# Self-attention maxima in single banks: three one-bank slots for two pair slots, and a fourth bank for the scores

## The chip, the cores and the metric

The kernel runs on one core of one Trainium2 chip. The metric is the device time of one execution in microseconds (us). TensorE (PE) does the matmuls and writes PSUM, whose 8 banks hold 512 fp32 values in each of 128 partitions; VectorE (DVE) and ScalarE (ACT) read it.

## The reference

A decoder layer on 2048 tokens of width 256: self-attention, cross-attention over 1601 keys, a quantised feed-forward network, with a layer norm after each. Only the self-attention matters here. It has 16 heads of width 16, 8 that look back and 8 that look ahead, with a linear bias:

```python
scores = jnp.einsum('bhqd,bhkd->bhqk', q, k) * (1.0 / np.sqrt(hd)) + bias[None]
attn = jax.nn.softmax(scores, axis=-1)
out = jnp.einsum('bhqk,bhkd->bhqd', attn, v)
```

## The kernel before

`attend_self` takes the heads in G = 4 groups of GH = 4, and the queries of a group in 4 chunks of 512. (Heads that look ahead run on reversed tokens, so all are causal.) The scores are computed twice. The first time, queries lie on the partitions, so that DVE can take each query's maximum: these are the *maxima* (`fill` with "max", L548 to 566, and the reduction at L513), in blocks of up to 512 keys. The chunk's maxima are then reduced (L517), scaled (L520), transposed by PE ("shift", L569), copied (L525) and written by DMA into a row of the query operand, so that the second product already has the maximum taken off. The second time, keys lie on the partitions: the *scores* (L605), of which ACT takes the exponential straight from PSUM (L494). The *weighing* (`weigh`, L587) multiplies the exponentials of a set, 4 heads by 128 keys, with the values into one output bank, which ACT copies (L486) and PE transposes ("out", L574) for DVE's division (L531, L534).

A head's operand has 64 rows. The heads of a group lie by turns on rows 0 to 63 and 64 to 127 (a *half*, j % 2), and two matmuls on different halves run side by side. `last_half` passes on which half ran last, so that a pair's order of halves begins with the other one. Blocks on the diagonal get two small mask matmuls per head (L564, L610).

The order on PE is written out ahead: `self_plan` lists the score tiles (their work is the width plus 220), places the stream of maxima, shifts and outputs evenly along the work, 0.46 of a group ahead of its scores, and `interleave` says after which tile each item is issued. In a set PE does scores 0, 1 and 2, then weighs the set before, then score 3; a tile's items come right behind it. Ahead of the first score stand 0.3 of the first group's maxima, and behind the last maximum 0.46 of a group of scores has none.

PSUM: three score banks, one output bank, and two slots of two banks each for the items. An item n waits until DVE has used item n - 2, a score until ACT has read the score three before it.

Of the kernel before, what the change touches and what calls it, by code (L numbers as in the profile page):

```python
# [20 lines left out]
ALU = mybir.AluOpType  # L21
AX = mybir.AxisListType.X

P = 128
BANK = 512
# [8 lines left out]
G, GH = 4, 4  # L34
# [4 lines left out]
HALF = 64  # L39
# [317 lines left out]
def max_items(g, c):  # L357

    out = []
    for t in range(CT):  # L360
        keys = P * (CT * c + t + 1)
        for j in range(0, GH, 2):
            for i in range(-(-keys // BANK)):
                out.append(("max", g, c, t, j, BANK * i, min(BANK, keys - BANK * i), i))
    return out

# [27 lines left out]
def attend_self(nc, d, m):  # L394
# [6 lines left out]
    sets = [key[:3] for key, _ in tiles if key[3] == 0]  # L401
    set_of = {key: i for i, key in enumerate(sets)}
    sets_until = lambda g, c: set_of[g, c, CT * (c + 1) - 1] + 1
    SRING, RING, SETS = 3, 2, 3
    with ExitStack() as ctx:
        sb = lambda name, shape, dt: ctx.enter_context(nc.sbuf_tensor(name, shape, dt))
        sem = lambda name: ctx.enter_context(nc.semaphore(name))
# [2 lines left out]
        mx = [sb(f"mx{c}", [P, GH, CT, c + 1], F32) for c in range(NCH)]  # L410
# [10 lines left out]
        aux_used = sem("aux_used")  # L421
# [6 lines left out]
        v_ready = sem("v_ready")  # L428

        s_ps = lambda n: m.psum[:, n % SRING, :]  # L430
        o_ps = m.psum[:, 3, :]
        pair = lambda n: m.psum[:, 4 + 2 * (n % RING):6 + 2 * (n % RING), :]
        aux = lambda n: m.psum[:, 4 + 2 * (n % RING), :]

        with nc.Block() as block:
            @block.sync
# [63 lines left out]
            @block.vector  # L500
            def _(dve):
                for c in range(NCH):
                    nc.vector.memset(mx[c][:], -3.0e38).then_inc(mx_preset, 1)
                dve.wait_ge(mx_preset, NCH)
                outs = 0
                for n, it in items:
                    bank = aux(n)
                    dve.wait_ge(aux_ready, n + 1)
                    g, c = it[1], it[2]
                    s = NCH * g + c  # L510
                    if it[0] == "max":
                        _, _, _, t, j, k0, keys, i = it
                        nc.vector.tensor_reduce(mx[c][:, j:j + 2, t, i], pair(n)[:, :, 0:keys], AX,  # L513
                                                ALU.max).then_inc(aux_used, 1)
                        if number["shift", g, c] == number[it] + 1 or it == max_items(g, c)[-1]:
                            dve.wait_ge(aux_used, n + 1)
                            nc.vector.tensor_reduce(mred[:, s % 2], mx[c][:], AX, ALU.max).then_inc(reduced, 1)  # L517
                            dve.wait_ge(reduced, s + 1)

                            nc.vector.tensor_scalar(shift[:, s % 2], mred[:, s % 2], -1.0 / SELF_ONE, None,  # L520
                                                    ALU.mult).then_inc(shift_ready, 1)
                    elif it[0] == "shift":
                        if s >= 2:
                            dve.wait_ge(shift_in, 32 * (s - 1))
                        nc.vector.tensor_copy(shift_T[:, s % 2, :], bank[0:GH * CT, 0:P // 2].bitcast(F16)).then_inc(aux_used, 1)  # L525
                    else:

                        o = bank.rearrange("p (t j w) -> p t j w", t=CT, j=GH)
                        r = recip[:, outs % 2]
                        outs += 1  # L530
                        nc.vector.reciprocal(r, o[:, :, :, HD]).then_inc(inverse, 1)  # L531
                        dve.wait_ge(inverse, outs)
                        cols = slice(GH * HD * g, GH * HD * g + GH * HD)
                        nc.vector.tensor_tensor(  # L534
                            m.attn[:, CT * c:CT * c + CT, cols].rearrange("p t (j d) -> p t j d", j=GH),
                            o[:, :, :, 0:HD], r.unsqueeze(3).to_broadcast([P, CT, GH, HD]), ALU.mult).then_inc(aux_used, 1)

            @block.tensor
            def _(pe):
                def fill(n, it, last_half):  # L540


                    bank = aux(n)
                    g, c = it[1], it[2]
                    s = NCH * g + c
                    if n >= RING:
                        pe.wait_ge(aux_used, n - RING + 1)
                    if it[0] == "max":  # L548
                        _, _, _, t, j, k0, keys, i = it
                        if (c, t, j, i) == (0, 0, 0, 0):  # L550
                            pe.wait_ge(m.group_in, group_loaded(g + 1))
                        q = CH * c + P * t
                        halves = (1, 0) if last_half == 0 else (0, 1)
                        for h in halves:
                            rows = slice(HALF * h, HALF * h + HALF)
                            last = nc.tensor.matmul(pair(n)[:, h, 0:keys], m.Q4[rows, g % 2, j // 2, q:q + P],  # L556
                                                    m.K4[rows, g % 2, j // 2, k0:k0 + keys], start=True, stop=True)
                        if k0 + keys == P * (CT * c + t + 1):

                            at = keys - P  # L560
                            for i, cut in enumerate((0, HALF)):
                                for h in halves:
                                    rows = slice(HALF * h, HALF * h + HALF)
                                    last = nc.tensor.matmul(pair(n)[:, h, at + cut:keys], big_half[rows, i, :],  # L564
                                                            half_qk[rows, i, cut:], start=False, stop=True,
                                                            skip_group_check=True)
                    elif it[0] == "shift":
                        pe.wait_ge(shift_ready, s + 1)
                        last = nc.tensor.transpose(bank[0:GH * CT, 0:P // 2].bitcast(F16),  # L569
                                                   shift[:, s % 2].rearrange("p j t -> p (j t)"), m.ident16)  # L570
                    else:
                        pe.wait_ge(o_copied, s + 1)
                        for t in range(CT):
                            last = nc.tensor.transpose(bank[:, P * t:P * t + P], o_sb[:, s % 2, P * t:P * t + P], m.ident)  # L574
                    last.then_inc(aux_ready, 1)
                    return halves[1] if it[0] == "max" else None

                def weigh(g, c, kt):

# [6 lines left out]
                    for j in range(GH):  # L586
# [4 lines left out]

                big_half, half_kq, half_qk = (x.rearrange("p (i c) -> p i c", i=2)
                                              for x in (m.big_half, m.half_kq, m.half_qk))
                last_half = None
                for x in head:
                    last_half = fill(*x, last_half)
                for n, (key, _) in enumerate(tiles):
                    g, c, kt, j = key
                    q0 = max(0, P * kt - CH * c)
                    if kt == 0 and j == 0:  # L600
                        pe.wait_ge(shift_in, 32 * (NCH * g + c + 1))
                    if n >= SRING:
                        pe.wait_ge(exp_done, n - SRING + 1)
                    rows = slice(HALF * (j % 2), HALF * (j % 2) + HALF)
                    last = nc.tensor.matmul(s_ps(n)[:, q0:], m.K4[rows, g % 2, j // 2, P * kt:P * kt + P],  # L605
                                            m.Q4[rows, g % 2, j // 2, CH * c + q0:CH * c + CH], start=True, stop=True)
                    if kt >= CT * c:

                        for i, width in enumerate((HALF, P)):
                            last = nc.tensor.matmul(s_ps(n)[:, q0:q0 + width], big_half[rows, i, :],  # L610
                                                    half_kq[rows, i, 0:width], start=False, stop=True,
                                                    skip_group_check=True)
                    last.then_inc(s_ready, 1)
                    last_half = j % 2
                    for x in after[key]:
                        last_half = fill(*x, last_half)
                    i = set_of[key[:3]]
                    if j == 2 and i:
                        weigh(*sets[i - 1])
                        last_half = None  # L620
                weigh(*sets[-1])
                for x in tail:
                    last_half = fill(*x, last_half)

# [1305 lines left out]
```

## Time and profile before

| | us |
|---|---|
| median of 3 runs | 1501.64 (1501.53 to 1502.53) |
| the profiled execution | 1504.01 |
| its span, first to last instruction | 1502.2 |
| self-attention, first maximum to last weighing | 58.7 to about 509 |

PE, DVE, ACT and POOL are busy 80%, 68%, 48% and 39% of the span, but the stages differ; so the stage of the change is read by itself. In a timeline, a row merges instructions of one kind that stand close together: its start, how long they take in all, and their count.

### The profile page before, as it was taken

Reading aid. Unit: us, or ns where it says so; the run is one execution under the profiler, and the core shown is the slowest. Engines: PE = TensorE matmul, PEld = TensorE weight load, DVE = VectorE, ACT = ScalarE, POOL = GpSimd, SP = SyncE. Lnnn points to the kernel's source line nnn. Section 1 sums busy time; section 2 is a strip of 40 time slices with the busy share of each in tenths; the row PEclk is TensorE's granted clock in tenths of the full one; section 3 lists DMA queues with packets and bytes.
Section 4 is the critical chain, followed back from the end, with each engine's and each line's share of the span. In section 5 each row is a group of like instructions: output and inputs, shape, how many; then the busy total and the mean of one; then the engine's idle time right before and its main releaser. Section 6 shows DMA issues by size and latency. Waiting matters only on the chain. (4 is left out here: it accounts for less than half of the span.)

```text
span 1502.2 us, 24093 instructions
## 1 busy us (share of the span) xinstructions
PE 1197.3 (80%) x9170; PEld 588.8 (39%) x9170; DVE 1017.9 (68%) x2067; ACT 718.9 (48%) x1430; POOL 582.8 (39%) x287
## 2 busy tenths in 40 slices
PE   6778899898898778889899999898989991574134
PEld 3422333333332455344444444444444431461023
DVE  6698788788883284667475757575756415886787
ACT  3145677777777531133344444444444552218732
POOL 8000000000000040056666676767675893505734
PEclk9779999999999967899999999999999995786566
DMA  3700020020000331611304040404040006300001
GB/s 102 187 17 1 2 46 2 2 46 1 2 2 1 129 112 45 155 21 57 77 13 120 14 120 14 120 14 120 14 109 25 11 13 208 120 1 1 0 0 57
DMA packets 36378, 78.84 MB, mean 52 GB/s; under 512 B 6242, under 2 KB 16515, under 8 KB 35879
## 3 DMA queue, kind: packets, MB, share of 16 engines
q1 hardware_dynamic: 36070, 77.03, 18.7%
q8 instruction: 73, 1.20, 0.3%
q0 software_dynamic: 192, 0.27, 0.3%
q14 instruction: 43, 0.34, 0.1%
HBM read 49.09 MB, written 28.18 MB: 51 GB/s over the span
## 5 line engine op out<-in xcount | busy, mean ns | idle before, releaser
L1111 POOL TENSOR_TENSOR total<-total,xprobs 128x1410 f32<-128x1410 f32 (+12 forms) x160 | 397.3, 2483 | 240.9 <-ACT xprobs L1159 236.4
L1159 ACT ACTIVATE xprobs<-psum 128x193 f32<-128x193 f32 (+5 forms) x560 | 222.7, 428 | 342.2 <-PE psum L1313 190.3
L494 ACT ACTIVATE probs<-psum 128x512 f32<-128x512 f32 (+3 forms) x640 | 296.7, 537 | 149.6 <-PE psum L610 83.5
L513 DVE TENSOR_REDUCE mx<-psum 128x2 f32<-128x1024 f32 (+3 forms) x320 | 324.2, 1060 | 56.8 <-PE psum L556 33.1
L1199 DVE CUSTOM_DVE_ANT_0 xjunk<-psum,contraction_rows 128x512 f16<-128x512 f32 (+3 forms) x448 | 239.5, 584 | 89.3 <-PE psum L1263 52.2
L1290 PE MATMUL psum<-xprobs,v_st 128*64 128x193 f32 (+5 forms) x1120 | 183.4, 443 | 7.6 <-ACT xprobs L1159 7.3
L605 PE MATMUL psum<-contraction_rows 64*128 64x512 f16 (+3 forms) x640 | 171.8, 356 | 17.2 <-ACT probs L494 13.1
L1258 PE MATMUL psum<-KHL,QHH 128*128 128x512 f16 (+3 forms) x448 | 147.7, 350 | 26.2 <-DMA KM<-xdense_qk 15.9
L1308 PE MATMUL psum<-QHH,KHL 128*128 128x193 f16 (+5 forms) x560 | 166.2, 303 | 2.9 <-ACT xprobs L1159 2.4
L556 PE MATMUL psum<-contraction_rows 64*128 64x512 f16 (+3 forms) x640 | 145.5, 367 | 26.6 <-DVE mx L513 23.6
L1309 PE MATMUL psum<-contraction_rows,KM 128*128 128x193 f16 (+5 forms) x560 | 165.1, 299 | 0.0
L587 PE MATMUL psum<-probs,v_stage 128*32 128x512 f32 (+3 forms) x1280 | 152.7, 549 | 0.4 <-ACT probs L494 0.4
L475 POOL COPY v_stage<-v_all 128x256 f32<-128x256 f32 x16 | 6.2, 398 | 372.4 <-PE psum L587 347.4
L605 PEld LDWEIGHTS psum<-contraction_rows 64*128 64x128 f16 x640 | 48.0, 94 | 175.7 <-ACT probs L494 161.3
L1290 PEld LDWEIGHTS psum<-xprobs,v_st 128*64 128x64 f32 (+1 forms) x1120 | 67.2, 137 | 95.5 <-issue 67.4
L1308 PEld LDWEIGHTS psum<-QHH,KHL 128*128 128x128 f16 (+1 forms) x560 | 55.0, 98 | 83.8 <-issue 48.3
L114 PE MATMUL psum<-contraction_rows 128*128 128x128 f16 (+3 forms) x816 | 80.1, 252 | 2.3 <-DVE xmx L1199 1.5
L1221 DVE TENSOR_TENSOR psum<-psum,xrecip 128x512 f32<-128x512 f32 (+2 forms) x32 | 18.7, 583 | 83.6 <-ACT xrecip L1147 83.6
L1258 PEld LDWEIGHTS psum<-KHL,QHH 128*128 128x128 f16 (+1 forms) x448 | 45.0, 101 | 72.0 <-issue 19.3
L114 PEld LDWEIGHTS psum<-contraction_rows 128*128 128x128 f16 (+1 forms) x816 | 53.0, 101 | 29.6 <-DVE xmx L1199 6.1
L1185 DVE CAST xdense<-psum 128x512 f16<-128x512 f32 (+1 forms) x48 | 27.5, 574 | 54.2 <-PE psum L114 54.1
L1309 PEld LDWEIGHTS psum<-contraction_rows,KM 128*128 128x128 f16 (+1 forms) x560 | 55.6, 99 | 19.9
(189 smaller groups left out, 1704.0 us busy)
## 6 DMA issues: line engine op xcount, KB each, us to landing
xdense_qk<-xdense SPq DMA_DIRECT2D x32, 400.2 KB, 4.1
QHH<-xdense_qk SPq DMA_DIRECT2D x16, 400.2 KB, 7.1
KHL<-xdense_qk SPq DMA_DIRECT2D x16, 400.2 KB, 7.1
contraction_rows<-dense_qk SPq DMA_DIRECT2D x48, 128.0 KB
at<-att_x SPq DMA_DIRECT2D x3, 2048.0 KB, 8.5
att_x<-att SPq DMA_DIRECT2D x8, 448.0 KB, 2.5
contraction_rows<-xdense_qk SPq DMA_DIRECT2D x8, 400.2 KB, 10.1
KM<-xdense_qk SPq DMA_DIRECT2D x8, 400.2 KB, 11.5
```

The costliest lines, as they stand in the source:

```text
L494: nc.scalar.activation(probs[:, i % SETS, j, q0:], s_ps(n)[:, q0:], ACT.Exp, scale=1.0 / SELF_ONE).then_inc(exp_done, 1)
L513: nc.vector.tensor_reduce(mx[c][:, j:j + 2, t, i], pair(n)[:, :, 0:keys], AX, ALU.max).then_inc(aux_used, 1)
L556: last = nc.tensor.matmul(pair(n)[:, h, 0:keys], m.Q4[rows, g % 2, j // 2, q:q + P], m.K4[rows, g % 2, j // 2, k0:k0 + keys], start=True, ...
L587: last = nc.tensor.matmul(o_ps[32 * j:32 * j + 32, q0:], m.v_stage[:, kt, j, :], probs[:, i % SETS, j, q0:], start=(kt == 0), stop=True, s ...
L605: last = nc.tensor.matmul(s_ps(n)[:, q0:], m.K4[rows, g % 2, j // 2, P * kt:P * kt + P], m.Q4[rows, g % 2, j // 2, CH * c + q0:CH * c + CH ...
L1111: nc.gpsimd.tensor_tensor(total[0:rows, c, :, q0:n], total[0:rows, c, :, q0:n], probs[0:rows, i % SETS, :, q0:n], ALU.add).then_inc(sum_do ...
L1159: nc.scalar.activation(probs[0:rows, i % SETS, h, lo:hi], s_ps(n)[0:rows, 0:hi - lo], ACT.Exp, scale=1.0 / XONE).then_inc(exp_done, 1)
L1199: nc.vector.tensor_tensor_reduce(out=junk[0:rows, n % RING, 0:keys], in0=bank[0:rows, 0:keys], in1=m.key_add[0:rows, k0:k0 + keys], scale= ...
L1258: last = nc.tensor.matmul(bank[0:rows, 0:keys], m.QHH[:, side, h, P * t:P * t + rows], m.KHL[:, side, h, k0:k0 + keys], start=True, stop=True)
L1290: last = nc.tensor.matmul(o_ps[XD * h:XD * h + XD, lo:hi], v_st[0:rows, p % 2, kt, XD * h:XD * h + XD], probs[0:rows, i % SETS, h, lo:hi], ...
L1308: nc.tensor.matmul(out, m.KHL[:, par, h, keys], m.QHH[:, par, h, cols], start=True, stop=True)
L1309: last = nc.tensor.matmul(out, m.KM[:, par, h, keys], m.QL[:, par, h, cols], start=False, stop=True, skip_group_check=True)
```

## The change

Each item of maxima becomes one head in one bank instead of two heads in two banks, so there are twice as many. They are ordered block by block with the four heads inside, where the blocks of a pair came together before. The items share three slots of one bank instead of two of two, and the scores get the bank that this frees, four instead of three. DVE reduces one bank an instruction. PE's fill writes one half, and its choice of the order of halves goes.

```diff
-        for j in range(0, GH, 2):
-            for i in range(-(-keys // BANK)):
+        for i in range(-(-keys // BANK)):
+            for j in range(GH):
                 out.append(("max", g, c, t, j, BANK * i, min(BANK, keys - BANK * i), i))
...
-    SRING, RING, SETS = 3, 2, 3
+    SRING, RING, SETS = 4, 3, 3
...
-        o_ps = m.psum[:, 3, :]
-        pair = lambda n: m.psum[:, 4 + 2 * (n % RING):6 + 2 * (n % RING), :]
-        aux = lambda n: m.psum[:, 4 + 2 * (n % RING), :]
+        o_ps = m.psum[:, 4, :]
+        aux = lambda n: m.psum[:, 5 + n % RING, :]
...
-                        nc.vector.tensor_reduce(mx[c][:, j:j + 2, t, i], pair(n)[:, :, 0:keys], AX,
-                                                ALU.max).then_inc(aux_used, 1)
+                        nc.vector.reduce_max(mx[c][:, j, t, i:i + 1], bank[:, 0:keys], AX).then_inc(aux_used, 1)
...
-                        halves = (1, 0) if last_half == 0 else (0, 1)
-                        for h in halves:
-                            rows = slice(HALF * h, HALF * h + HALF)
-                            last = nc.tensor.matmul(pair(n)[:, h, 0:keys], m.Q4[rows, g % 2, j // 2, q:q + P],
-                                                    m.K4[rows, g % 2, j // 2, k0:k0 + keys], start=True, stop=True)
+                        rows = slice(HALF * (j % 2), HALF * (j % 2) + HALF)
+                        last = nc.tensor.matmul(bank[:, 0:keys], m.Q4[rows, g % 2, j // 2, q:q + P],
+                                                m.K4[rows, g % 2, j // 2, k0:k0 + keys], start=True, stop=True)
                         if k0 + keys == P * (CT * c + t + 1):
...
                             for i, cut in enumerate((0, HALF)):
-                                for h in halves:
-                                    rows = slice(HALF * h, HALF * h + HALF)
-                                    last = nc.tensor.matmul(pair(n)[:, h, at + cut:keys], big_half[rows, i, :],
-                                                            half_qk[rows, i, cut:], start=False, stop=True,
-                                                            skip_group_check=True)
+                                last = nc.tensor.matmul(bank[:, at + cut:keys], big_half[rows, i, :],
+                                                        half_qk[rows, i, cut:], start=False, stop=True,
+                                                        skip_group_check=True)
```

The remaining lines of the diff take `last_half` out of `fill` and its calls.

## Rows read from the trace of the kernel before

**Rows 1.** Busy time of each engine by stretch; columns as the header says.

```profile
core 0: us, PE busy (x) PEld busy (x) DVE busy (x) ACT busy (x) POOL busy (x), PEclk, DMA share, GB/s
58.70:84.00 25.30, 13.51 (x107) 5.17 (x106) 22.66 (x30) 0.00 (x0) 0.98 (x3) 0.51 0.62 150
...
323.20:426.30 103.10, 92.79 (x918) 34.68 (x916) 85.71 (x100) 75.78 (x165) 1.60 (x4) 1.00 0.01 2
...
464.20:509.40 45.20, 35.92 (x297) 11.17 (x294) 1.29 (x5) 36.15 (x79) 0.00 (x0) 1.00 0.01 1
```

**Rows 2.** Waits, 323.2 to 426.3 us: who for whom, us, times, longest.

```profile
PEld psum L605 <- ACT probs L494: 39.2, 70, 0.8
ACT probs L494 <- PE psum L605: 15.8, 28, 1.3
ACT probs L494 <- PE psum L610: 10.8, 15, 1.0
DVE mx L513 <- PE psum L556: 8.6, 17, 1.0
PEld psum L556 <- DVE mx L513: 6.6, 12, 0.8
DVE mx L513 <- PE psum L564: 6.5, 13, 1.1
...
PEld psum L569 <- DVE mx L513: 3.1, 4, 1.3
```

**Rows 3.** Timeline of all engines in the tail.

```profile
start us, us, engine line op out<-in xcount [idle before <-releaser]
...
484.93 2.07 ACT L494 ACTIVATE probs<-psum 128x512 f32<-128x512 f32 x4 [0.33 <-PE psum L605]
...
485.58 0.39 PE L605 MATMUL psum<-contraction_rows 64*128 64x512 f16 x1 [0.47 <-ACT probs L494]
...
485.90 1.06 PE L587 MATMUL psum<-probs,v_stage 128*32 128x512 f32 x8
486.89 0.25 PEld L605 LDWEIGHTS psum<-contraction_rows 64*128 64x128 f16 x3 [0.84 <-ACT probs L494]
486.90 0.60 PE L605 MATMUL psum<-contraction_rows 64*128 64x512 f16 x3
487.32 2.06 ACT L494 ACTIVATE probs<-psum 128x512 f32<-128x512 f32 x4 [0.32 <-PE psum L605]
```

**Rows 4.** Timeline of PE in one group: weighings, first and last of 41, some between.

```profile
323.53 1.06 PE L587 MATMUL psum<-probs,v_stage 128*32 128x512 f32 x8
326.06 1.06 PE L587 MATMUL psum<-probs,v_stage 128*32 128x512 f32 x8
...
345.36 1.06 PE L587 MATMUL psum<-probs,v_stage 128*32 128x512 f32 x8
348.60 1.06 PE L587 MATMUL psum<-probs,v_stage 128*32 128x512 f32 x8
351.20 1.06 PE L587 MATMUL psum<-probs,v_stage 128*32 128x512 f32 x8
353.59 1.06 PE L587 MATMUL psum<-probs,v_stage 128*32 128x512 f32 x8
356.92 1.06 PE L587 MATMUL psum<-probs,v_stage 128*32 128x512 f32 x8
...
426.63 0.64 PE L587 MATMUL psum<-probs,v_stage 128*32 128x512 f32 x4
```

**Rows 5.** Groups of instructions by form, 58 to 515 us: busy us, mean ns.

```profile
L513 DVE TENSOR_REDUCE mx<-psum 128x2 f32<-128x1024 f32 x224 | 265.8, 1221 | 36.8 <-PE psum L556 33.1 <-PE psum L564 2.5
...
L513 DVE TENSOR_REDUCE mx<-psum 128x2 f32<-128x512 f32 x32 | 21.9, 688 | 8.0 <-PE psum L564 7.8
...
L513 DVE TENSOR_REDUCE mx<-psum 128x2 f32<-128x256 f32 x32 | 13.3, 419 | 6.1 <-PE psum L564 5.9
```

**Rows 6.** Timeline of DVE: reductions back to back.

```profile
332.71 3.49 DVE L513 TENSOR_REDUCE mx<-psum 128x2 f32<-128x1024 f32 x3 [0.90 <-PE psum L556]
336.62 2.96 DVE L513 TENSOR_REDUCE mx<-psum 128x2 f32<-128x512 f32 x3 [0.42 <-PE psum L564]
```

**Rows 7.** Timeline of all engines around a shift.

```profile
320.60 1.23 DVE L513 TENSOR_REDUCE mx<-psum 128x2 f32<-128x1024 f32 x1
...
322.42 0.22 PE L569 MATMUL psum<-c,shift 128*16 128x128 f16 x1 [0.33 <-DVE shift L520]
...
322.79 0.38 PE L556 MATMUL psum<-contraction_rows 64*128 64x512 f16 x2
...
323.01 0.59 PE L556 MATMUL psum<-contraction_rows 64*128 64x512 f16 x2
...
323.21 3.82 DVE L513 TENSOR_REDUCE mx<-psum 128x2 f32<-128x1024 f32 x4 [0.33 <-PE psum L556]
```

**Rows 8.** Timeline of all engines around an early shift.

```profile
113.01 0.09 PEld L569 LDWEIGHTS psum<-c,shift 128*16 128x16 f16 x1 [1.98 <-DVE mx L513]
...
113.77 1.71 PE L587 MATMUL psum<-probs,v_stage 128*32 128x512 f32 x8
```

**Rows 9.** Busy time of each engine by stretch, behind that shift.

```profile
115.00:120.00 5.00, 4.81 (x56) 2.17 (x54) 2.86 (x4) 2.48 (x8) 0.00 (x0) 0.75 0.02 4
```

More of the change, by code:

```diff
@@ L539, in _, with fill @@
             def _(pe):
-                def fill(n, it, last_half):
+                def fill(n, it):
                     bank = aux(n)
@@ L575, in fill @@
                     last.then_inc(aux_ready, 1)
-                    return halves[1] if it[0] == "max" else None
                 def weigh(g, c, kt):
@@ L593, in _ @@
                                               for x in (m.big_half, m.half_kq, m.half_qk))
-                last_half = None
                 for x in head:
-                    last_half = fill(*x, last_half)
+                    fill(*x)
                 for n, (key, _) in enumerate(tiles):
@@ L613, in _ @@
                     last.then_inc(s_ready, 1)
-                    last_half = j % 2
                     for x in after[key]:
-                        last_half = fill(*x, last_half)
+                        fill(*x)
                     i = set_of[key[:3]]
@@ L619, in _ @@
                         weigh(*sets[i - 1])
-                        last_half = None
                 weigh(*sets[-1])
                 for x in tail:
-                    last_half = fill(*x, last_half)
+                    fill(*x)
 class Norm:
```

## The prediction

> **What bounds the kernel now.** I read the windows by stage first. The self-attention stage runs from 58.7 to 509.4 us and is the only one that the diff touches; what follows hangs on it in a row, so a microsecond won or lost here is one of the total. The stage has a head (maxima only, to 84), a start, three alike groups of 103.1 us, and a tail of 45.2 us without maxima [rows 1]. In a group no engine is full: PE is busy 92.8 of 103.1, DVE 85.7, ACT 75.8. So I read the waits next: the score matmul waits for ACT (39.2 us, but this counts weighings in which PE worked), ACT for scores (15.8 + 10.8), DVE for maxima (8.6 + 6.5), PE for DVE (6.6) [rows 2]. All three wait on each other through PE, which works in a fixed order: s3, s0, s1, s2, weigh, with fills of maxima in between. So the unit to count is a *stretch*, from the start of one weighing to the start of the next.
>
> The tail shows the bare loop, 2.39 us [rows 3]: the exponential of score 3 ends at 485.53 (0.60 after its start), which frees the bank for score 2 at 485.58; the weighing follows at 485.90, score 3 at 486.89 (0.99 on), its exponential at 487.32 (0.43 on). So 0.60 + 0.05 + 0.32 + 0.99 + 0.43 = 2.39.
>
> In a group [rows 4] a stretch with two pair fills takes 2.39 to 2.53 (323.53 to 326.06, 351.20 to 353.59) and one with three 3.2 to 3.4 (345.36 to 348.60, 353.59 to 356.92). From 323.53 to 426.63 there are 40: 24 full ones take 64.4 us (18 with at most two pairs, mean 2.52, and 6 with three, mean 3.18), 8 behind or ahead of narrow weighings 14.5, 4 with an output transpose 12.9, 4 with a shift 11.3.
>
> **The fourth score bank.** Score 2 then waits for the exponential of the earlier score 2, long done. It leaves the loop; the weighing waits for exponential 3 itself, at an equal 0.05: 0.60 + 0.05 + 0.99 + 0.43 = 2.07 [rows 3]. ACT allows it: four exponentials end 2.07 after the first begins. Tail: some 13 full stretches at -0.32 and 5 narrow ones at about -0.3 give **-5.7 us**.
>
> **Reductions cut in two.** A pair of full banks takes 1.221, one of half the columns 0.688 [rows 5]. Back to back, three full pairs take 3.49, so the step is (3.49 - 1.22) / 2 = 1.135; a half, a pair and a pair take 2.96, so the half's step is 2.96 - 1.22 - 1.135 = 0.605 [rows 6]. Each split thus costs DVE 2 x 0.60 - 1.135 = 0.07 back to back and at most 2 x 0.688 - 1.221 = 0.155 where nothing overlaps. I take 0.07 (rows 6 are this very instruction). 80 pairs a group: +5.4 on 85.7 busy.
> The page "VectorE: DVE Perf Modes" of the Trainium skill (section on the errata of trn2) gives a PSUM read 120 cycles at 0.96 GHz beside one per element, 125 ns an instruction. That lies between the two bounds; by it a group's 80 splits would be an estimated 10 us of DVE in place of 5.4, and the measured step of rows 6 decides here.
>
> **Three single slots for two pairs.** Here I expect the loss. Follow a full stretch after the change, from the start of a weighing: 0.99 to score 3 and, on the other half of the array, the first single fill; 0.42 from a fill to its reduction (322.79 to 323.21) [rows 7]; 0.69 in which that holds the bank; 0.05; the fourth fill can then be written, since it takes the first one's bank, and 0.31 later (323.22 to 323.53) comes the weighing: **2.46**. A fifth fill adds a step: **3.06**. If the first fill lies on score 3's half it starts 0.215 later: three scores on halves 1, 0, 1 take 0.60 where one takes 0.385 [rows 3]. That gives 2.67 and 3.27; the old choice of the half's order, which is gone, avoided it. Loop and DVE are each shorter than this.
> How many fills: an item each 104,832 / 164 = 639 units of the planner's work, and a full tile is 732, so four or five a full stretch (now two or three pairs). Laid out in the planner's order, 11 of the 24 full stretches have five and 13 four or fewer. Blocks of 384, 256 and 128 keys hold a bank for 0.55, 0.42 and 0.28 (rows 5 give 0.155 beside 1.04 ns a column) and shorten a stretch whose first fills they are; where the scores are narrow too, PE's own work or the loop of 2.07 sets the end. Row by row, the 11 come to 3.27 three times, 3.09, 3.07, 3.05, 2.89, 2.86, 2.85 and twice 2.51 (mean 2.97), the 13 to 2.67 three times, 2.60, 2.51, 2.49, 2.45 three times, 2.40, 2.25, 2.20 and 2.10 (mean 2.45): 64.5 us against 64.4 [rows 4, 5]. What the score bank gives, the maxima's slots take.
> The 8 narrow stretches: 1.65 to 1.8 where few fills fall, 2.2 to 2.4 in three that now hold four singles: 15.4 against 14.5. The 4 with an output: 11.9 against 12.9, since a single queues less ahead of the transpose.
>
> **The shift.** PE waits in order for DVE to finish a chunk's last maximum, reduce it and scale it: from the end of that reduction to PE's transpose 0.6 us (321.83 to 322.42) [rows 7]. Now the last pair is filled ahead of a weighing and reduced under it. With singles in the new order the last of four falls behind the weighing: at 1.2 it is written (masks 0.08 more), reduced from 1.7 to 2.4, the shift passes at 3.0, and only then come the other scores and fills, and the next weighing at 4.07. All four shifts of a group lie so (one of them with two scores fewer to follow, 3.64; one 4.05): 15.8 against 11.3, **+4.6 us**. Queued behind that wait are scores, so ACT, and the fills, so DVE.
>
> **The sum.** A group: 0.1 + 0.9 - 1.0 + 4.6 = +4.7 (rounded), three of them **+14.1**. Head and start: 24 pairs by 0.07, and stretches of six singles (6 x 0.605 = 3.6 of DVE against 3 x 1.135 = 3.4) with narrower ones that balance them: **+3**. Tail -5.7. Total +11.4. The profiled execution took 1504.01 (span 1502.2), so 1515.4 by its time; against the median, 1501.64, **1513.0**. Matmul and mask columns are unchanged in number, other stages too: nothing for them. The dropped order of halves costs only where named; single fills alternate halves by themselves.
> Bounds: each full stretch is known to about 0.1, 24 by 3 by 0.1 = 7 us either way; forecast alone 1505 to 1521.
>
> **Rivals.** What a measurement tells from no change is 0.2%, 3 us.
> *Faster: the maxima never hold the loop.* If PE gets a bank back 0.4 us sooner than 0.42 + 0.69 says, or fills start under the weighing, every full stretch gains the tail's 0.32: a group 24 x -0.32 + 4.6 + 0.9 - 1.0 = -3.2, three -9.6, with +3 and -5.7: **1489**. It decides once the path of 2.46 falls under 2.14. For it: DVE is only 83% busy. Against: stretches with three pairs already stretch to 3.2 to 3.4.
> The Trainium skill's page "Perfetto Trace Analysis" (Optimizing Scalar/DVE Operations) advises breaking up instructions where Vector is not saturated and causes bubbles on others. Rows 1 and 2 show both; by that rule it would be this rival.
> *No change: the shift stays covered.* If the last reductions end as early as now, the +4.6 goes and a group comes out even: 3 - 5.7 = -2.7, **1499**. For it: the ring holds less undone work (1.8 against 2.3 us). Against: the item order.
> *Dearer reductions.* At 0.155 a split instead of 0.07 a group has 80 x 0.087 = 7 us more DVE, on the path in about half: 3 x 3.5 on top: **1524**.
> *The clock falls.* At 113.01 PE's weight loads had stood 1.98 us for a shift and the next weighing took 1.71, not 1.06, with a granted clock of 0.75 over 115 to 120 [rows 8, 9], part of it at 1.2 GHz instead of 2.4. New shifts leave PE idle about 1.4; at 1.5 us each, 12 cost 18: **1531**. Against: present shifts wait up to 1.3 with the clock at 1.00 [rows 1, 2].
>
> **How the numbers follow.** Forecast 0.47, faster 0.17, no change 0.13, dearer reductions 0.13, clock 0.10. Slower by over 0.2%: 0.47 + 0.13 + 0.10 = 0.70; same 0.13; faster 0.17. The range 1489 to 1530 leaves out little below and the clock's case above.
>
> **What would show it.** Right: tail stretches of 2.07; reductions of 512 columns near 0.69; full stretches of 2.45 to 2.67 and 3.05 to 3.27; PE waiting at each shift over a microsecond, twice now; DVE idle more, not less; groups near 108. Wrong: groups under 103 with the fills waiting for no bank, or shifts at 2.8 as now.

## The result, and the profile after

The changed kernel takes 1520.15 us (median of 4 runs, 1517.84 to 1524.9) beside 1501.59 for the kernel before: a ratio of 1.0128 [1.0106, 1.0149], slower by 1.3%. Its profiled execution took 1519.23 us with a span of 1517.4, 15.2 more than the span before; the medians differ by 18.6.

The windows come first, one for each stretch that [rows 1] has: head, one group, tail. A second group is shown because it ran at full clock.

```profile
core 0: us, PE busy (x) PEld busy (x) DVE busy (x) ACT busy (x) POOL busy (x), PEclk, DMA share, GB/s
58.90:84.20 25.30, 20.92 (x108) 8.62 (x105) 23.94 (x53) 0.00 (x0) 1.08 (x4) 0.54 0.66 150
...
158.11:267.81 109.70, 96.45 (x918) 36.48 (x916) 91.74 (x180) 75.47 (x165) 1.61 (x4) 1.00 0.11 17
336.41:446.44 110.03, 97.63 (x917) 37.11 (x916) 91.91 (x181) 75.32 (x165) 1.61 (x4) 0.98 0.01 2
488.87:528.40 39.53, 32.81 (x289) 8.93 (x287) 0.68 (x2) 34.56 (x76) 0.00 (x0) 1.00 0.01 2
```

A group that took 103.1 us takes 110.0 and 109.7. PE executes as many matmuls as before (918) and DVE 181 instructions in place of 100, yet DVE's share only goes from 83% to 84%: the loss is no full engine. Three groups went from 310.4 us (154.88 to 465.30) to 330.8 (158.11 to 488.87), so +20.3; head and start cost 3.2 (from 154.88 to 158.11, 0.3 of it because the stage began later); the tail, to the start of the last copy of an output, shrank from 43.4 to 38.9, so -4.5. That is +19.0 at the end of the stage, near the 18.6 of the medians. The stages behind it, which no edit touches, came out 3.8 us shorter in this pair of profiles. The two executions lie 2.4 us above and 0.9 below the medians of their kernels, so this may be spread between executions; its cause is not shown.

The waits in one group, 336.4 to 446.4 us (who for whom, us, times, longest), beside [rows 2]:

```profile
PEld psum L597 <- ACT probs L493: 28.9, 39, 1.2
ACT probs L493 <- PE psum L597: 22.0, 25, 1.6
PEld psum L552 <- DVE mx L512: 18.1, 41, 0.8
...
DVE mx L512 <- PE psum L558: 8.7, 13, 1.9
...
PEld psum L563 <- DVE mx L512: 5.8, 4, 1.6
...
PE psum L563 <- DVE shift L518: 5.4, 4, 1.4
```

PE's wait for a bank of maxima went from 6.6 us (12 times) to 18.1 (41 times), its wait at the four shifts from 3.1 to 5.8, and ACT's for scores rose with them. The reductions, by form (58 to 530 us: busy us, mean ns, idle before), beside [rows 5], and DVE six in a row, beside [rows 6]:

```profile
L512 DVE TENSOR_REDUCE mx<-psum 128x1 f32<-128x512 f32 x448 | 280.0, 683 | 29.6 <-PE psum L552 22.4 <-PE psum L558 5.1
...
L512 DVE TENSOR_REDUCE mx<-psum 128x1 f32<-128x256 f32 x64 | 23.9, 419 | 11.3 <-PE psum L558 10.7
```

```profile
237.79 3.68 DVE L512 TENSOR_REDUCE mx<-psum 128x1 f32<-128x512 f32 x6
```

One bank takes 683 ns, and six in a row have a step of (3.68 - 0.68) / 5 = 0.60.

Weighings on PE's timeline (start, duration), beside [rows 4]: stretches of 3.30, 2.53, 2.15 us, then of 2.61 and 2.70.

```profile
336.41 1.06 PE L580 MATMUL psum<-probs,v_stage 128*32 128x512 f32 x8
339.71 1.07 PE L580 MATMUL psum<-probs,v_stage 128*32 128x512 f32 x8
342.24 1.07 PE L580 MATMUL psum<-probs,v_stage 128*32 128x512 f32 x8
344.39 1.06 PE L580 MATMUL psum<-probs,v_stage 128*32 128x512 f32 x8
...
353.64 1.07 PE L580 MATMUL psum<-probs,v_stage 128*32 128x512 f32 x8
356.25 1.07 PE L580 MATMUL psum<-probs,v_stage 128*32 128x512 f32 x8
358.95 1.06 PE L580 MATMUL psum<-probs,v_stage 128*32 128x512 f32 x8
```

The tail on the timeline of all engines, beside [rows 3]: 2.07 us from weighing to weighing, the third score directly behind a weighing as one of four in a row. The first line is from the tail's start: there scores wait 1.00 us for a row of shifts, written by DMA, that comes late.

```profile
494.38 0.60 PE L597 MATMUL psum<-contraction_rows 64*128 64x512 f16 x3 [1.00 <-DMA contraction_rows<-shift_T_rows]
...
503.68 1.06 PE L580 MATMUL psum<-probs,v_stage 128*32 128x512 f32 x8 [0.21 <-ACT probs L493]
...
504.68 0.86 PE L597 MATMUL psum<-contraction_rows 64*128 64x512 f16 x4
...
505.75 1.07 PE L580 MATMUL psum<-probs,v_stage 128*32 128x512 f32 x8 [0.21 <-ACT probs L493]
```

A shift on the timeline of all engines, beside [rows 7]. The weighing ahead of it began at 442.32.

```profile
443.55 0.38 PE L552 MATMUL psum<-contraction_rows 64*128 64x512 f16 x1
...
444.05 0.69 DVE L512 TENSOR_REDUCE mx<-psum 128x1 f32<-128x512 f32 x1 [0.39 <-PE psum L558]
444.77 0.20 DVE L515 TENSOR_REDUCE mred<-mx 128x16 f32<-128x48 f32 x1
...
445.30 0.09 PEld L563 LDWEIGHTS psum<-c,shift 128*16 128x16 f16 x1 [1.44 <-DVE mx L512]
445.33 0.22 PE L563 MATMUL psum<-c,shift 128*16 128x128 f16 x1 [1.32 <-DVE shift L518]
```

The chunk's last maximum is written 1.23 behind the weighing's start, reduced from 1.73 to 2.42, and the shift passes at 3.0. PE stands 1.3 us in order for it; the next weighing comes at 446.44, 4.12 after the last. In the kernel before, that last reduction ran under the weighing.

And the clock. Behind another shift of the same group PE's timeline has a weighing of 1.45 us where all others of its size take 1.06, and the next one 1.18 for 0.85:

```profile
377.18 0.22 PE L563 MATMUL psum<-c,shift 128*16 128x128 f16 x1 [1.44 <-DVE shift L518]
...
377.81 1.45 PE L580 MATMUL psum<-probs,v_stage 128*32 128x512 f32 x8
...
381.07 1.18 PE L580 MATMUL psum<-probs,v_stage 128*32 128x384 f32 x8
```

From 158 to 489 us there are three such places, at 270.44 (1.51 for 0.85), 377.81 and 446.44 (1.81 for 1.06); the kernel before has none between 155 and 465 but the weighing with which that stretch begins. The granted clock over 264 to 374 and 374 to 465 us is 0.98 and 0.96, where it was 1.00 and 1.00: for part of the time 1.2 GHz in place of 2.4.

**The account of a group.** The three periods of 109.70, 110.00 and 110.03 us (from 158.11, 267.81 and 336.41) hold the same 40 stretches, the last from another point of the cycle and overlapping the second, and differ in few, so the disturbances can be taken out. In the first a score waits 0.77 us for a row of shifts that comes late, and a stretch takes 2.95 where the two others have 1.94. In the second two stretches beside the slow weighing take 2.63 and 2.55 where the first period has 2.24 and 1.62; in the third 3.26 and 1.95 for the same two. Without these 1.01, 1.32 and 1.35 each period takes **108.7**: three values from different disturbances agree to 0.1. The undisturbed change thus costs 108.7 - 103.1 = 5.6 a group, 16.8 in three; disturbances add 4.7 (330.8 less three times 108.7), of which the kernel before had 1.1 of its own (310.4 less three times 103.1). 16.8 + 4.7 - 1.1 = 20.4, the 20.3 measured.

### The profile page after: what moved, and what is told of

Read it like the earlier page. It is cut to its first block and busy times, and to the rows that moved or that the text cites. A ratio compares the mean times of both kernels' runs of the same rounds, so it can differ in the third digit from the quotient of the medians.

```text
span 1517.4 us, 24413 instructions
## 1 busy us (share of the span) xinstructions
PE 1213.2 (80%) x9170; PEld 594.9 (39%) x9170; DVE 1042.6 (69%) x2387; ACT 716.9 (47%) x1430; POOL 583.1 (38%) x287
## 3 DMA queue, kind: packets, MB, share of 16 engines
q1 hardware_dynamic: 36070, 77.03, 18.6%
## 5 line engine op out<-in xcount | busy, mean ns | idle before, releaser
L512 DVE TENSOR_REDUCE mx<-psum 128x1 f32<-128x512 f32 (+3 forms) x640 | 347.8, 604 | 55.5 <-PE psum L558 28.9
L552 PE MATMUL psum<-contraction_rows 64*128 64x512 f16 (+3 forms) x640 | 196.4, 366 | 30.3 <-DVE mx L512 24.8
L1248 PE MATMUL psum<-KHL,QHH 128*128 128x512 f16 (+3 forms) x448 | 146.7, 348 | 25.1 <-DMA KM<-xdense_qk 15.1
L597 PE MATMUL psum<-contraction_rows 64*128 64x512 f16 (+3 forms) x640 | 161.6, 355 | 1.8 <-DMA contraction_rows<-shift_T_rows 1.8
L597 PEld LDWEIGHTS psum<-contraction_rows 64*128 64x128 f16 x640 | 46.6, 94 | 129.9 <-ACT probs L493 108.1
L552 PEld LDWEIGHTS psum<-contraction_rows 64*128 64x128 f16 x640 | 53.2, 95 | 96.4 <-DVE mx L512 82.9
L1211 DVE TENSOR_TENSOR psum<-psum,xrecip 128x512 f32<-128x512 f32 (+2 forms) x32 | 18.6, 583 | 83.7 <-ACT xrecip L1137 83.7
## 6 DMA issues: line engine op xcount, KB each, us to landing
KM<-xdense_qk SPq DMA_DIRECT2D x8, 400.2 KB, 11.4
```

The source lines that it names most:

```text
L512: nc.vector.reduce_max(mx[c][:, j, t, i:i + 1], bank[:, 0:keys], AX).then_inc(aux_used, 1)
L552: last = nc.tensor.matmul(bank[:, 0:keys], m.Q4[rows, g % 2, j // 2, q:q + P], m.K4[rows, g % 2, j // 2, k0:k0 + keys], start=True, stop=True)
L1248: last = nc.tensor.matmul(bank[0:rows, 0:keys], m.QHH[:, side, h, P * t:P * t + rows], m.KHL[:, side, h, k0:k0 + keys], start=True, stop=True)
```

## The experiments

The theory was that of the prediction: cut, slots and score bank nearly cancel, and the loss comes from where a chunk's last maximum now falls. The rivals: that the cut itself makes DVE too dear, that three single slots do, and that the clock does. Each ratio is to the kernel before on the same chip, with its 95% interval; diffs are against the changed kernel unless said.

**The fourth score bank taken away**, the freed bank unused.

```diff
-    SRING, RING, SETS = 4, 3, 3
+    SRING, RING, SETS = 3, 3, 3
```

> The changed kernel with three score banks, one bank left unused. Theory 1: the tail goes back to 2.39 us a stretch (4.5 us lost); in the groups the maxima's path (2.6 for four fills, 3.1 to 3.3 for five) sets full stretches, so those lose 0.1 at most and only the narrow ones 0.2 to 0.3 each (2 to 3 us a group): 1527 to 1534 in all. Theory 2 (the fourth score bank is worth the tail alone): 1524 to 1526. If it were worth its 0.32 in every full stretch, 1548 or more.

1536.22 us, 1.0236 [1.0162, 1.0309]. Weighings on PE's timeline:

```profile
360.52 1.07 PE L580 MATMUL psum<-probs,v_stage 128*32 128x512 f32 x8
363.13 1.06 PE L580 MATMUL psum<-probs,v_stage 128*32 128x512 f32 x8
365.83 1.06 PE L580 MATMUL psum<-probs,v_stage 128*32 128x512 f32 x8
369.13 1.06 PE L580 MATMUL psum<-probs,v_stage 128*32 128x512 f32 x8
```

2.61, 2.70 and 3.30: the very stretches of the changed kernel. So in most full stretches with maxima the fourth score bank gives nothing; the maxima's slots set them. It does shorten the four lightest of a group's 24, with three or four fills (2.00 to 2.24 with it, 2.29 to 2.51 without, 1.4 us a group), the narrow stretches (1.62 in place of 1.86) and the tail (2.07 in place of 2.39). The time is 2 us above the 1534 expected at most; the clock fell more often, too (weighings of 1.93, stretches of 4.81).

**Half the columns reduced**, an instruction as before for each head and block. Every second key is left out of the maxima.

```diff
-                        nc.vector.reduce_max(mx[c][:, j, t, i:i + 1], bank[:, 0:keys], AX).then_inc(aux_used, 1)
+                        nc.vector.reduce_max(mx[c][:, j, t, i:i + 1], bank[:, 0:keys:2], AX).then_inc(aux_used, 1)
```

> The changed kernel with the maxima taken over every second key only (half the columns are left out of each reduction). Theory 1 (the hold of a bank, 0.68 us, lies on the path of a full stretch once for four fills and twice for five): with a hold of 0.42 full stretches fall to about 2.33 and 2.7, a shift's stretch by 0.3: about 10 us a group, 1482 to 1492 in all. Theory 3 (PE's own order, the same half twice in a row and serial masks, sets the stretches, and DVE waits for it): only the shifts gain, 1514 to 1517.

1470.83 us, 0.978 [0.9725, 0.9835], more than expected. By form (58 to 480 us), a full bank's reduction:

```profile
L512 DVE TENSOR_REDUCE mx<-psum 128x1 f32<-128x256 f32 x448 | 163.4, 418 | 93.7 <-PE psum L552 75.9 <-PE psum L558 16.7
```

It takes 418 ns for 683, and a group 98.5 us (206.18 to 304.65); the start, which the expectation had left out, gained 14.5 us as well. Full stretches with four fills fell by that 0.265 once (2.52 to 2.25, 2.70 to 2.44), those with five by up to twice as much (3.30 to 2.77), as the path has it. So a bank's holding time is on the path, though DVE is busy 84% of a group: the rival "the maxima never hold the loop" is gone. The edit takes work off DVE in all as well; the sizes of these steps, not the total, point to the hold. The shift stretches still take 3.4 to 3.85.

**A fourth single slot in place of the fourth score bank.**

```diff
-    SRING, RING, SETS = 4, 3, 3
+    SRING, RING, SETS = 3, 4, 3
...
-        o_ps = m.psum[:, 4, :]
-        aux = lambda n: m.psum[:, 5 + n % RING, :]
+        o_ps = m.psum[:, 3, :]
+        aux = lambda n: m.psum[:, 4 + n % RING, :]
```

> The changed kernel with four single slots and three score banks. Theory 1: no full stretch waits for a slot any more, but score 2 is back in the loop (2.39 and a fill behind it, 2.5 to 2.6 with four fills) and five reductions take 3.0, so full stretches stay at 2.7 in the mean; shifts stay at about 4.1 since more maxima queue ahead of them; the tail loses 4.5: 1522 to 1532. Theory 4 (three single slots are simply too few, which is the whole loss): 1500 to 1508.

1509.74 us, 1.0049 [1.0022, 1.0075]: better than expected, and there my reading of a stretch was too narrow. Full stretches on PE's timeline:

```profile
345.75 1.06 PE L580 MATMUL psum<-probs,v_stage 128*32 128x512 f32 x8
348.36 1.07 PE L580 MATMUL psum<-probs,v_stage 128*32 128x512 f32 x8
350.96 1.07 PE L580 MATMUL psum<-probs,v_stage 128*32 128x512 f32 x8
353.67 1.06 PE L580 MATMUL psum<-probs,v_stage 128*32 128x512 f32 x8
356.52 1.07 PE L580 MATMUL psum<-probs,v_stage 128*32 128x512 f32 x8
```

2.61, 2.60, 2.71 and 2.85, with five, four, five and five fills; the same four stretches of the changed kernel take 2.60, 2.70, 3.30 and 2.87. With four banks filled ahead of a weighing, DVE has work all through it (from 350.00 it runs 18 reductions in a row, 10.65 us), and I had counted only what follows it. So the rival that three slots are too few is right in part: the time lies nearer to its 1500 to 1508 than to theory 1's. The bank is worth more as a slot than as a score bank: 1.0049 for 1.0128. Shift stretches stayed at 3.8 to 4.7, as their place did.

**The heads' order swapped**, to move the first fill of a stretch to the other half of the array.

```diff
-            for j in range(GH):
+            for j in (1, 0, 3, 2):
```

> The changed kernel with the four heads of a block in the order 1, 0, 3, 2, which flips the half of every single fill. Theory 1 (a first fill on score 3's half starts 0.215 us later): stretches of four wide fills that took 2.52 to 2.53 take 2.70, those of 2.70 take 2.52, five-fill ones of 3.30 and 3.06 to 3.07 trade places too, and the total stays within 4 us of the changed kernel. Theory 5 (halves do not matter, the two sizes have another cause): each stretch keeps its size.

1518.96 us, 1.0094 [1.0057, 1.0131]. Full stretches trade as theory 1 has it, though by 0.13 to 0.2 where the formula has 0.215: of those shown above, 2.61 and 2.70 became 2.74 and 2.53, and the 3.30 behind them 3.11. The total missed: it is 8.4 us below the changed kernel on the same chip (1527.39, the last run below), not within 4. What I had not reckoned with is the shift: three of a group's four pass 2.8 behind the weighing in place of 3.0, and the four shift stretches sum to 15.0 for 16.0, about what the group gains (107.8 for 108.7 without slow weighings). The three groups also hold three slow places, where the changed kernel in that run has five.

**The shift four items later**, on PE and DVE alike, with nothing else changed.

```diff
-        items += [(group * place(i / len(stream)), it) for i, it in enumerate(stream)]
+        items += [(group * place((i + 4 * (it[0] == "shift")) / len(stream)), it) for i, it in enumerate(stream)]
```

> The changed kernel with each shift placed four items later in the stream. Theory 1 (the shift's wait is the loss): the four stretches with a shift in a group fall from 4.1, 4.1, 3.7 and 4.1 us to about 3.0, so 4.5 us a group and 13.5 in all; PE stands less than 0.5 us at a shift, so the clock dips behind it go too and give about 3 us more: a time of 1501 to 1507 where the changed kernel takes 1520. Theory 2 (twice as many reductions and the smaller slots are the loss, the shift only happens to stand where DVE is late): DVE's work and the slots are the same, so the time stays within 4 us of 1520.

1511.08 us, 1.0045 [1.0018, 1.0072], above the 1501 to 1507 of theory 1. PE's weight loads for all 16 shifts waited 4.2 us in all, for 25.1, and shift stretches fell to 3.08, 3.65, 3.56 and 2.44. But the kernel is still slower than the one before, because a new wait came (waits, 150 to 480 us):

```profile
PEld psum L597 <- DMA contraction_rows<-shift_T_rows: 6.4, 3, 3.2
```

The row of a chunk's shifts now reaches the scores that need it too late, three times in this window and six (10.8 us) in the whole stage; one stretch that waits takes 5.89 us, and slow weighings follow. The groups from 166.56 and 273.37 take 106.8 and 108.9. With the stretch that waits and the one behind it put at the 1.95 and 3.07 that they take in the changed kernel, they come to an estimated 103.9 and 103.8, for 108.7: the shift's move alone takes most of a group's loss away, and the late row gives it back.

**The same with everything earlier.** A lead of 0.49 of a group in place of 0.46 moves all maxima ahead by 0.03 x 104,832 / 639 = 4.9 items, so the shift stays about where it was and its maxima come sooner.

```diff
-LEAD = 0.46
+LEAD = 0.49
...
+        items += [(group * place((i + 4 * (it[0] == "shift")) / len(stream)), it) for i, it in enumerate(stream)]
```

> The changed kernel with the shift four items later and the lead of the maxima 0.49 in place of 0.46, so that the last chunk's shift row comes in time. In the run with the later shift alone, one stretch a group waited 1.8 to 3.7 us for that row. Theory 1: shift stretches of 3.0 to 3.6 us stay, that wait goes, and the clock's dip behind it, together some 8 to 11 us: 0.993 to 1.002 of the kernel before. Theory 2: the cut still costs, 1.005 or more.

1502.62 us, 0.9979 [0.9953, 1.0006]: in the total the whole loss is gone, with the same 640 reductions, three slots and four score banks. One group and a shift in it:

```profile
321.56:425.63 104.07, 95.24 (x918) 35.79 (x917) 91.11 (x181) 75.47 (x166) 1.60 (x4) 1.00 0.01 2
```

```profile
321.56 1.06 PE L580 MATMUL psum<-probs,v_stage 128*32 128x512 f32 x8
...
322.88 0.22 PE L563 MATMUL psum<-c,shift 128*16 128x128 f16 x1
```

DVE is as busy (91.1 us) as in the changed kernel. The group takes 104.1, still 1.0 more than in the kernel before, which the shorter tail pays. The shift passes 1.32 behind the weighing's start with no wait for DVE before it. No score waits for a late row in this group, and the clock is 1.00.

**The other way round: the pairs of the kernel before, put where the change puts the shift.** Diff against the kernel before; a hundredth of a group later suffices.

```diff
-LEAD = 0.46
+LEAD = 0.45
```

> The kernel before, with pairs and all else as it was, and only the lead of the maxima 0.45 of a group in place of 0.46. By the planner's rule every shift then stands behind a fill of its chunk's last pair with no weighing between. Theory 1 (what costs is the place of the last maximum against the weighing, not the cut in two): shift stretches rise from 2.6 to 3.1 us to about 4.1 (0.99 + 0.42 + 1.22 + 0.6 + 0.9 for what follows), some 1.2 us at each of 16 shifts and the clock's dips behind them: 1517 to 1526, as slow as the changed kernel. Theory 2 (the cut itself costs): a lead shorter by a hundredth of a group does nothing, 1500 to 1504.

1523.58 us, 1.0138 [1.0103, 1.0174]: with pairs, two-bank slots and three score banks the kernel is as slow as the change. A group takes 108.75 (326.52 to 435.27). The same picture at the shift, all engines:

```profile
326.52 1.06 PE L587 MATMUL psum<-probs,v_stage 128*32 128x512 f32 x8
...
327.53 0.60 PE L556 MATMUL psum<-contraction_rows 64*128 64x512 f16 x2
...
328.25 1.23 DVE L513 TENSOR_REDUCE mx<-psum 128x2 f32<-128x1024 f32 x1 [0.56 <-PE psum L564]
...
330.07 0.22 PE L569 MATMUL psum<-c,shift 128*16 128x128 f16 x1 [1.85 <-DVE shift L520]
...
330.75 0.64 PE L587 MATMUL psum<-probs,v_stage 128*32 128x512 f32 x4
```

The last pair is filled behind the weighing, PE stands 1.85, the stretch takes 4.23. The group's four: 4.23, 4.14, 4.25 and 4.05, so 16.7 for 11.3, +5.4. The group's +5.65 has more terms: slow weighings at 370.69 and 384.92 make three stretches longer by 2.3 in all (3.51, 1.99 and 3.71, where their undisturbed likes take 2.44, 1.87 and 2.61), and the other full stretches give 2.1 back. Without the slow weighings the group is some 3.3 longer than before.

**The later shift on pairs**, two items (as much work as four single ones), and the same with the lead of 0.49. Diffs against the kernel before; the second adds the line of LEAD.

```diff
-        items += [(group * place(i / len(stream)), it) for i, it in enumerate(stream)]
+        items += [(group * place((i + 2 * (it[0] == "shift")) / len(stream)), it) for i, it in enumerate(stream)]
```

> The kernel before with each shift placed two pair items later, the same share of the stream. Theory 1: its stretches with a shift are already near the others (2.6 to 3.1 us), so at most 0.3 us is won at each of 16 shifts: 1497 to 1501, against 1501.6. Theory 2: no difference at all, 1501 to 1502. If moving the shift were worth the same here as in the changed kernel (over 10 us), theory 1's account of where the wait came from would be wrong.

> The kernel before with each shift two pair items later and the lead 0.49: what the two edits that helped the single slots do for the pairs. Theory 1: the pairs' shifts stand well already, so nothing beyond 0.3 us at each of 16: 1497 to 1503, 0.996 to 1.001 of the kernel before. If it came to 0.990 or less, the gain of the four slots would be one of place alone.

1505.53 us, 0.9993 [0.9963, 1.0022], and 1505.63, 1.0019 [0.9993, 1.0045]: nothing, both times. The weight loads' wait at the 16 shifts fell from 17.6 us to 4.1 in the first, yet its shift stretches sum to 11.7 a group where they were 11.3. The first also waits 6.4 us for late rows, the second 1.4, so these do not hide a gain in both. With pairs the shift was already covered; the idle time that the profile puts down to it was not what it cost.

**Four single slots and the better place together.** Three score banks, four slots, shift four items later, lead 0.49: the diffs above in one.

> Four single slots, three score banks, the shift four items later and the lead 0.49. Theory 1: the same as with four single slots, less about 1.1 us at each shift and the dips: 14 to 18 us below that run, 1506 to 1516. Theory 2: as that run.

1488.02 us, 0.9893 [0.9862, 0.9923]: 21.7 below four single slots, where 14 to 18 was expected, and faster than both kernels. A group:

```profile
261.71:361.24 99.53, 94.28 (x918) 36.91 (x917) 89.49 (x181) 75.31 (x165) 1.60 (x4) 1.00 0.11 19
```

99.5 us with PE busy 94.3 of them; shift stretches of 2.5 to 3.3. It gains 3.6 us a group on the kernel before, against which the same place with pairs won nothing: the place pays only with the finer items, and these only in that place.

**The changed kernel once more**, no edit, to see how far the clock accounts for the spread of its times.

> The changed kernel itself, beside the others on one chip: 1.010 to 1.015 of the kernel before, groups of 110 us with shift stretches of 4.1, 4.1, 4.1 and 3.7, and one or two weighings longer than 1.06 us behind shifts.

1527.39 us, 1.0152 [1.0109, 1.0195], just above the 1.010 to 1.015 expected. PE's timeline behind a shift:

```profile
282.86 0.22 PE L563 MATMUL psum<-c,shift 128*16 128x128 f16 x1 [1.29 <-DVE shift L518]
283.97 1.91 PE L580 MATMUL psum<-probs,v_stage 128*32 128x512 f32 x8
288.07 1.06 PE L580 MATMUL psum<-probs,v_stage 128*32 128x512 f32 x8
```

Here the weighing takes 1.91 and its stretch 4.10, where the undisturbed period of the same run has 2.82 for it. Its two groups take 112.1 (228.27 to 340.37) and 110.8 (340.37 to 451.19). The stretches beside slow weighings are longer than their undisturbed likes by 0.83, 0.51, 1.27 and 0.82 in the one and 0.82, 1.10 and 0.24 in the other: 3.4 and 2.2, which leaves 108.7 and 108.7. The other stretches repeat to a few hundredths. So the part of the change that doesn't vary is 108.7 a group, and what varies most from run to run is how often the clock falls behind a shift.

## Why the prediction was right, and where its sizes were off

**Head and start, +3:** measured +3.2, in part by luck. DVE's windows answer the reason given: 22.66 to 23.94 us busy in the head. But the two shift stretches of the start went from 4.35 and 4.29 to 5.00 and 4.94, which the forecast put at nothing, and the start of the kernel before has slow weighings at 113.77 and 126.41 (1.71 and 1.68 for 1.06), of which the changed kernel's has none.

**The reductions, 0.07 each back to back:** borne out; the step of 0.60 [rows 6] came again, and DVE's work in a group rose by 6.2 where 5.4 was forecast. By the page "VectorE: DVE Perf Modes" of the Trainium skill (section on the errata of trn2) it was an estimated 10; the step of 0.60 is 0.07 above one element per cycle at 0.96 GHz, not 0.125, so the trace differs from the page. The rival of dearer reductions is out: DVE's price did not decide, as the later shift with the greater lead shows, which pays for all 640 reductions and loses nothing in the total.

**Full stretches, 64.4 to 64.5:** 65.05 in the period at full clock. There those of four fills or fewer take 2.00 to 2.73 and those of five 2.60 to 3.30; the rows of the forecast go from 2.10 to 2.67 and from 2.51 to 3.27. (What the prediction says of single stretches of the kernel before is too narrow: of its 24, four with two pairs take 2.60 to 2.78 and one with three 2.69. Its sum of 64.4 has them.) That what the score bank gives is taken by the slots is confirmed twice: without the fourth score bank most of these stretches don't change, with a fourth slot they fall. The path as I followed it holds for three slots; that it starts at the weighing fails for four.

**Narrow stretches, 15.4:** 15.5 without the late row. **Outputs, 11.9:** 12.2, for 12.9 before.

**The shift, 15.8 a group:** 16.0. Three of the four lie as forecast, written at 1.2, reduced from 1.7 to 2.4, passed at 3.0, next weighing at 4.07 (4.12); the fourth passes at 3.46. The reason is shown from both sides, slow weighings aside: undone on singles it takes 4.6 of a group's 5.6 away, made on pairs it costs a group 3.3. The rival that the shift stays covered is out.

**The tail, -5.7:** measured -4.5. Its full stretches are 2.07 as forecast. What is missing is a wait that the forecast put at nothing: for the late row of shifts shown above the third stretch takes 2.42 and the fourth, with an output, 2.56. In the repeated run, where no score waits there, they take 1.25 and 2.45, which would make the tail -5.8.

**The group's sum, +4.7, is the term that was too small:** three of them were to cost 14.1 and cost 20.3. Undisturbed a group takes 108.7, +5.6: against its four forecast sums (107.6 in all) 0.5 more in the full stretches, 0.02 each and within the bound named for them, and 0.6 in outputs, shifts and narrow ones. The rest, 3.6 us over three groups, is one late row of shifts (1.0) and, for the most part, what I had put among the rivals as all or nothing: the clock. It fell at three places of the profiled run, at 1.2 to 1.35 us each, not at all twelve shifts for 1.5 each; in the repeated run more often. So the forecast and a part of that rival came true together. The evidence against that rival was weak: the 1.3 of [rows 2] is the wait of the weight loads; PE itself stood 0.99 at most at the shifts of those groups, and stands 1.29 to 1.44 now.

The total, 1513 for 1520.15, is off by half a per cent, but of the change itself the forecast has +11.4 for 18.6. In the stage, +19.0 in the pair of profiles, the groups are short by 6.2, the tail by 1.2 and the start by 0.2.

**The rule of the page "Perfetto Trace Analysis" of the Trainium skill** (Optimizing Scalar/DVE Operations), that breaking up instructions may let work complete sooner where Vector isn't full but causes bubbles on other engines, spoke for faster. As the change stood, the trace goes against it: PE's waits for maxima grew from 6.6 to 18.1 us a group. With the shift in its place it is no loss, and with a fourth slot as well the finer instructions gain 1.1%, which pairs in that place don't. What decided here was the order of PE's work and the number of slots.

**Open:** what sets when the clock falls at a shift (waits of equal length, 1.3 to 1.4 us, were followed by weighings of 1.06 and of 1.91); what the greater lead would do alone on singles, which was not tried (beside the later shift it cuts the wait for late rows in the stage from 10.8 to 1.7 us); and the 3.8 us behind the stage.

## What to carry to other kernels

When an engine works strictly in order, look for the instruction that waits for another engine to finish a batch, and ask whether the last item of that batch is issued ahead of the long instruction before it or behind it: here one long weighing of 1.06 us on the wrong side cost 1.4 to 1.5% with either version of the code, the clock's falls included. A change of granularity moves that point without a line of the order being edited, so compare the two kernels with the place mended in both before judging the granularity. And give a spare buffer to the queue whose consumer runs dry: the same bank gave 1.0236 unused, 1.0128 as a score bank and 1.0049 as a slot for maxima.

## What the runs showed of the hardware

A wait of PE of 1.3 to 1.4 us at a shift is sometimes followed by a granted clock at its lower level: the weighing then takes 1.3 to 1.9 us for 1.06, and the stretches beside it 1.2 to 1.6 more in all. The length of the wait alone does not decide: at two early shifts of the changed kernel PE stood 1.97 and 1.98, and the next weighings took 1.07 and 1.06. Behind the shifts of the three groups of the kernel before, where PE stood 0.99 at most, the clock did not fall. Reductions of half the columns with a stride of two take as long as a contiguous one of as many elements (418 ns beside 419). And ACT, with four score banks, runs 53 exponentials of 512 columns in 27.19 us with no idle time shown, 0.51 each, though one alone takes 0.60. ACT's timeline in the tail of the changed kernel:

```profile
496.31 27.19 ACT L493 ACTIVATE probs<-psum 128x512 f32<-128x512 f32 x53
```
